# Group-norm statistics as single fp32r matmuls, and sums of y and x on GpSimd in other pieces and at other times

## The chip, the cores and the metric

The kernel runs on one core of one Trainium2 chip. The metric is the device time of one execution in microseconds, lower is better.

## The reference

For each of 16 images x (1024 channels, 32 x 32 = 1024 positions), with 512 inner channels:

```
t, p, g = Wt x, Wp x, Wg x                      # 1x1 convolutions, 1024 -> 512 channels
att[o]  = sum over the image of a_o p^o g       # o = 0, 1, 2 (Taylor terms of an RBF kernel)
y       = sum over o of att[o] a_o t^o
z       = Wz y                                  # 512 -> 1024 channels
out     = (z - mean(z)) / sqrt(var(z) + 1e-5) * gn_w + gn_b + x
```

Mean and variance are over a whole image (channels and positions).

## The kernel before, in words

**Precision.** TensorE works in fp32r. Every fp32 operand is split into a high part (a cast on ScalarE, `x_hi`, `b_hi`, `y_hi`) and a low part (raw minus high, on VectorE, `x_lo`, `b_lo`, `y_lo`), and every product is three matmuls: hi x hi, hi x lo, lo x hi (`three_pass`, L361 to L363). All of them are 128 x 128 weights against 512 columns.

**Stage 1, p and g (up to 1234 us).** For each image the products with Wp and Wg are made with seven block products instead of eight (stages j = 0 to 6 of `pg_image`). The operands of some are sums of blocks: those of the weights (`a_sum`, VectorE, once, in image 0) and those of x. The sums of x are 512 columns wide, and GpSimd makes them (`b_sum`, L1196): first `R11 = R12 - R11` and `RT = R22 - R11` (in image 0 by VectorE, `first_b_sum`), then `R12 = R22 - R12` for four channel tiles (read by stage 3), then `RT = R21 - RT` for four (read by stage 5). In image 0 GpSimd starts the third group once all low parts of stage 2 are there (`b_lo_ready` at 12). In image 0 VectorE also makes the low parts of the weights (`a_split`, L780): those of stage 5, then of stage 4, behind stage 3's b splits. VectorE then reads the banks and multiplies p with g (`add_bank` L799, `times` L811). Stage 4 of TensorE waits for the first products of `times`.

**Stage 2, t, y and z.** The body for image b runs in this order on TensorE: `t_group(b, 1)` (second half of the columns, 8 channel tiles k, four banks each, so 12 matmuls per k), `z_stage(b, 0)`, `t_group(b + 1, 0)`, then `z_stage(b, 1)` to `z_stage(b, 6)`. y is 512 channels in 4 blocks (Y11, Y12, Y21, Y22, each 128 x 2 x 512). Each z stage has 24 matmuls. Bodies of two images form a hardware loop (images 2 to 13); images 0, 1, 14 and 15 stand outside it.

- x for the t groups comes in pairs of channel tiles q = 0 to 3 (`load_x` on the SP queue, `split_x` on ScalarE L615 and on VectorE L919). There are two buffers, so the cast for q waits until TensorE has used q - 2. The order on ScalarE and VectorE between them is written by hand: for the next image's first half q = 1, q = 2, then one row of the last image's output (`scale` on VectorE L1018, `finish` on ScalarE L675), then the split of y for z stage 1, then q = 3, then the split for z stage 2, then three more rows.
- ScalarE writes u (`t_to_u`, L632), VectorE multiplies it with the bank (`u_to_w`, L927, counts `w_ready` up by one per tile of 512).
- GpSimd makes four sums of y per image (`y_sums`, L1222), each in one instruction of 2 x 512 columns: `Y11 = Y12 - Y11` (behind two tiles of w), `YT = Y22 - Y11` (behind four), `Y12 = Y22 - Y12`, and behind the y_lo of z stage 1 `YT = Y21 - YT`. ScalarE waits for `y_summed` before it casts them for z stages 1, 3, 4 and 5. For the last image GpSimd also makes the y_lo of the last three stages (L1257).

**Group norm of image b - 1, inside the body of image b.** VectorE reads the banks (`read_z` L958), takes `bn_stats` (L969) and `bn_aggr` (L978) into `mean_var` (per partition). Over partitions: `stat_means` (L404) is one fp32 matmul of `ones` with `mean_var` (2 columns), issued by TensorE behind channel tile k = 2 of `t_group(b, 1)`; `deviations` are three VectorE steps of one column (L983, L985, L987); `stat_squares` (L409) is a second fp32 matmul behind k = 4; `variance` (L993) is one step. GpSimd makes the factors from it (`channel_factors`, L1184 to L1192), and `scale` waits for them. `z_stage(b, 0)` waits for `st_step` before it writes the bank that held the sums.

## Time and profile before

| | |
|---|---|
| median of 3 runs | 2624.86 us (2623.23 to 2625.84) |
| profiled execution, its own time | 2623.92 us |
| its span in the trace | 2622.0 us |
| TensorE (PE) busy | 2553.6 us, 97%, 11202 matmuls |
| VectorE (DVE) busy | 1939.8 us, 74% |
| ScalarE (ACT) busy | 877.4 us, 33% |
| GpSimd (POOL) busy | 603.1 us, 23% |

The busy share of TensorE counts from the start of a matmul to its modelled end, and matmuls overlap: a matmul of 512 columns lasts 0.39 us in the records and the next one starts 0.23 us behind it. So single stalls are read from start to start in the timeline, and the waits from the view that says who waited for whom. PEld is the weight load of TensorE.

### The profile page before, as it was taken

The page shows a single profiled execution, that of the slowest core. Times are in us where ns is not written, and L with a number is a line of the kernel's source. Part 1 is how long each engine was busy: PE and PEld are TensorE (multiplying, and loading weights), DVE is VectorE, ACT ScalarE, POOL GpSimd, SP SyncE. Part 2 cuts the span into 40 slices and gives each one's busy share as a digit, 9 for nine tenths or more (in the row PEclk, how much of TensorE's full clock was granted, in tenths as well). Part 3 has the DMA queues.
Part 4 walks back from the last instruction along what each step waited for, and adds up shares of the span by engine and source line. Part 5 has one row for each costly group of instructions (what it writes and reads, how often), then busy time and mean ns, then how long its engine had stood idle before and what let it go on. Part 6 is the DMA issues. An engine that isn't in the chain of part 4 may idle for free.

```text
span 2622.0 us, 34240 instructions
## 1 busy us (share of the span) xinstructions
PE 2553.6 (97%) x11202; PEld 2097.6 (80%) x11202; DVE 1939.8 (74%) x2807; ACT 877.4 (33%) x1295; POOL 603.1 (23%) x392
## 2 busy tenths in 40 slices
PE   7999999999999999999999999999999999999995
PEld 5888888888888888888888788887888878788884
DVE  8776667777666777766778777877778667777777
ACT  4222222222222222223433433344333433344333
POOL 2332234333223334321101111011101111011102
PEclk9999999999999999999999999999999999999998
DMA  4111111111111111112324543355334543345334
GB/s 161 49 49 65 65 48 64 48 48 48 64 64 48 64 48 48 48 64 88 115 102 145 193 154 131 118 177 181 125 129 146 193 147 132 125 177 178 128 145 161
DMA packets 111386, 280.57 MB, mean 107 GB/s; under 512 B 7840, under 2 KB 7840, under 8 KB 111264
## 3 DMA queue, kind: packets, MB, share of 16 engines
q1 hardware_dynamic: 93984, 216.04, 24.7%
q10 hardware_dynamic: 17280, 62.92, 6.1%
q8 instruction: 74, 1.21, 0.2%
q14 instruction: 48, 0.39, 0.1%
HBM read 211.82 MB, written 67.11 MB: 106 GB/s over the span
## 4 chain that ended last, share of the span: by engine, by line
PE 81%; DVE 10%; issue 4%; ACT 3%; ACTq 0%; DMA 0%; POOL 0%; DVEq 0%; SPq 0%; POOLq 0%
PE bank_a L361 14%; PE bank_a L363 14%; PE bank_a L362 14%; PE bank_b L361 13%; PE bank_b L363 13%; PE bank_b L362 13%; DVE x_lo L919 2%; DVE stats L969 2%; DVE flat_t L811 1%; ACT x_hi L615 1%; DVE split_b L793 1%; DVE z_sb L958 1%; DVE fin L1018 1%; ACT fin L675 1%; ACT y_hi L655 0%
## 5 line engine op out<-in xcount | busy, mean ns | idle before, releaser
L793 DVE TENSOR_TENSOR split_b<-flat_t,split_b 128x512 fp32r<-128x512 f32 x448 | 405.3, 912 | 336.9 <-ACT split_b L539 336.9
L1196 POOL TENSOR_TENSOR flat_t<-flat_t 128x512 f32<-128x512 f32 x248 | 405.4, 1656 | 783.8 <-DVE split_b L793 760.3
L539 ACT CAST split_b<-flat_t 128x512 fp32r<-128x512 f32 x448 | 279.8, 625 | 876.3 <-PE bank_a L363 430.8
L361 PE MATMUL bank_a<-split_b,split_a 128*128 128x512 f32 x768 | 301.3, 392 | 10.2 <-DVE split_b L793 6.9
L361 PE MATMUL bank_b<-split_b,split_a 128*128 128x512 f32 x768 | 300.4, 391 | 5.2 <-DVE split_a L780 3.5
L362 PE MATMUL bank_a<-split_b,split_a 128*128 128x512 f32 x768 | 300.4, 391 | 0.0
L363 PE MATMUL bank_a<-split_b,split_a 128*128 128x512 f32 x768 | 300.2, 391 | 0.0
L362 PE MATMUL bank_b<-split_b,split_a 128*128 128x512 f32 x768 | 298.9, 389 | 0.0
L363 PE MATMUL bank_b<-split_b,split_a 128*128 128x512 f32 x768 | 298.9, 389 | 0.0
L919 DVE TENSOR_TENSOR x_lo<-x_raw,x_hi 128x1024 fp32r<-128x1024 f32 x128 | 216.7, 1693 | 92.3 <-ACT x_hi L615 92.2
L1222 POOL TENSOR_TENSOR y_raw<-y_raw 128x1024 f32<-128x1024 f32 x64 | 167.9, 2623 | 365.9 <-DVE y_raw L927 268.6
L615 ACT CAST x_hi<-x_raw 128x1024 fp32r<-128x1024 f32 x128 | 135.1, 1056 | 343.6 <-PE bank_a L363 180.6
L811 DVE SCALAR_TENSOR_TENSOR flat_t<-flat_t 128x512 f32<-128x512 f32 x192 | 239.0, 1282 | 0.1
L655 ACT CAST y_hi<-y_raw 128x512 fp32r<-128x512 f32 x224 | 128.2, 621 | 265.7 <-PE bank_a L363 128.3
L361 PE MATMUL bank_b<-x_hi,w_hi 128*128 128x512 f32 x512 | 201.8, 394 | 11.6 <-DVE x_lo L919 11.5
L361 PE MATMUL bank_a<-x_hi,w_hi 128*128 128x512 f32 x512 | 201.5, 394 | 8.3 <-DVE x_lo L919 8.3
L675 ACT ACTIVATE fin<-fin,shift_b 128x1024 f32<-128x1024 f32 x120 | 138.6, 1155 | 190.0 <-DVE fin L1018 164.1
L1184 POOL TENSOR_TENSOR st<-st 128x1 f32<-128x1 f32 x16 | 8.9, 556 | 834.4 <-DVE st L993 834.4
L363 PE MATMUL bank_a<-x_hi,w_lo 128*128 128x512 f32 x512 | 199.6, 390 | 0.0
L363 PE MATMUL bank_b<-x_hi,w_lo 128*128 128x512 f32 x512 | 199.5, 390 | 0.0
L362 PE MATMUL bank_b<-x_lo,w_hi 128*128 128x512 f32 x512 | 199.4, 389 | 0.0
L362 PE MATMUL bank_a<-x_lo,w_hi 128*128 128x512 f32 x512 | 199.4, 389 | 0.0
(121 smaller groups left out, 4899.7 us busy)
## 6 DMA issues: line engine op xcount, KB each, us to landing
x_raw<-in_x_dram SPq DMA_DIRECT2D x132, 512.0 KB, 3.7
flat_t<-in_x_dram SPq DMA_DIRECT2D x61, 1024.0 KB, 4.9
fin<-in_x_dram SPq DMA_DIRECT2D x120, 512.0 KB, 5.2
out_dram<-fin ACTq DMA_DIRECT2D x116, 512.0 KB, 3.5
flat_t<-in_x_dram SPq DMA_DIRECT2D x4, 512.0 KB, 9.4
flat_t<-in_wpg_t_dram SPq DMA_DIRECT2D x4, 512.0 KB, 10.2
z_sb<-in_wt_t_dram SPq DMA_DIRECT2D x4, 512.0 KB, 5.2
z_sb<-in_wz_t_dram SPq DMA_DIRECT2D x4, 512.0 KB, 6.6
```

Of the source, the lines that this page charges most:

```text
L361: nc.tensor.matmul(bank, hi_w, hi_x, start=first, stop=False, skip_group_check=resumed)
L362: nc.tensor.matmul(bank, hi_w, lo_x, start=False, stop=False, skip_group_check=resumed)
L363: return nc.tensor.matmul(bank, lo_w, hi_x, start=False, stop=last, skip_group_check=resumed)
L539: nc.scalar.copy(b_hi[:, k, :], flat_t[:, 4 * B_FROM[j] + k, :]).then_inc(b_hi_ready, 1)
L615: nc.scalar.copy(x_hi[:, at:at + 2, :], x_raw[:, q % 2, :, :]).then_inc(x_hi_ready, 1)
L655: nc.scalar.copy(y_hi[:, slot, :], y_from(j, odd)[:, k, :]).then_inc(y_hi_ready, 1)
L675: nc.scalar.activation(row, row, ACT.Identity, bias=shift_b[:, m:m + 1]).then_inc(fin_done, 1)
L793: nc.vector.tensor_tensor(b_lo[:, k, :], flat_t[:, 4 * B_FROM[j] + k, :], b_hi[:, k, :].bitcast(FP32), ALU.subtract).then_inc(b_lo_ready, 1)
L811: nc.vector.scalar_tensor_tensor(out=tmp_b[:, n, :], in0=p_in, scalar=1.0, in1=g_in, op0=ALU.mult, op1=ALU.mult, accum_out=att_part[:, ord ...
L919: nc.vector.tensor_tensor(x_lo[:, at:at + 2, :], x_raw[:, q % 2, :, :], x_hi[:, at:at + 2, :].bitcast(FP32), ALU.subtract).then_inc(x_lo_r ...
L1196: nc.gpsimd.tensor_tensor(d, i0, i1, op).then_inc(b_summed, 1)
L1222: nc.gpsimd.tensor_tensor(dst, in0, in1, ALU.subtract).then_inc(y_summed, 1)
```

## The change

Three edits.

1. **Statistics.** `ones` and the two-column operands become fp32r. The value to be summed (mean, then variance plus squared deviation) is split into a high and a low column of `st_split` (`split_stat`: a copy and a subtraction on VectorE, each behind a wait). One fp32r matmul then sums both columns, and the next VectorE step adds the two results: `deviations` in the step that was there, `variance` with one step more. `ones_r` is copied once at the start. Before, the second column of each matmul was not used (the mean of the variances, and a column of zeros).
2. **Sums of y.** Each of the four is made in two instructions of 512 columns (k = 0, 1), each with waits for its own k only. The casts of ScalarE wait for their own block.
3. **Sums of x in image 0.** The third group starts once the first low part of stage 2 is there (`b_lo_ready` at 9 instead of 12). The fourth group waits for the low parts of the weights of stages 5 and 4 (`a_lo_ready` at 24).

```diff
--- before.py
+++ after.py
@@ -139,6 +139,8 @@
         alpha2 = sb("alpha2", [P, NB, 3])
         coef = sb("coef", [P, NB, 3])
         ones = sb("ones", [P, P])
+        ones_r = sb("ones_r", [P, P], FP32R)
+        st_split = sb("st_split", [P, 4], FP32R)
         wz_rowsum = sb("wz_rowsum", [P, MZ])
         z_bias = sb("z_bias", [P, MZ])
         stats = sb("stats", [P, MZ * NH, 6])
@@ -213,6 +215,9 @@
         mv_ready = sem("mv_ready")
         st_step = sem("st_step")
         st_summed = sem("st_summed")
+        st_hi_ready = sem("st_hi_ready")
+        st_lo_ready = sem("st_lo_ready")
+        ones_ready = sem("ones_ready")
         rstd_ready = sem("rstd_ready")
         shift_ready = sem("shift_ready")
         ab_ready = sem("ab_ready")
@@ -229,7 +234,7 @@
         block = ctx.enter_context(nc.Block())
 
         LAST = NB - 1
-        ST_STEPS = 4
+        ST_STEPS = 5
 
 
         @block.sync
@@ -400,13 +405,14 @@
 
             def stat_means(b, bank):
 
-                pe.wait_ge(mv_ready, b + 1)
-                nc.tensor.matmul(bank[:, 0:2], ones[:, :], mean_var[:, :], start=True, stop=True).then_inc(st_summed, 1)
+                pe.wait_ge(ones_ready, 1)
+                pe.wait_ge(st_lo_ready, 2 * b + 1)
+                nc.tensor.matmul(bank[:, 0:2], ones_r[:, :], st_split[:, 0:2], start=True, stop=True).then_inc(st_summed, 1)
 
             def stat_squares(b, bank):
 
-                pe.wait_ge(st_step, ST_STEPS * b + 3)
-                nc.tensor.matmul(bank[:, 2:4], ones[:, :], st[:, 3:5], start=True, stop=True).then_inc(st_summed, 1)
+                pe.wait_ge(st_lo_ready, 2 * b + 2)
+                nc.tensor.matmul(bank[:, 2:4], ones_r[:, :], st_split[:, 2:4], start=True, stop=True).then_inc(st_summed, 1)
 
             def t_group(b, h, use, stat_bank=None):
 
@@ -644,7 +650,7 @@
                     elif j == 6:
                         act.wait_ge(w_ready, SET * (2 * b + 2))
                     else:
-                        act.wait_ge(y_summed, 4 * b + {1: 2, 3: 3, 4: 1, 5: 4}[j])
+                        act.wait_ge(y_summed, 8 * b + {1: 2, 3: 4, 4: 0, 5: 6}[j] + k + 1)
                     if k == 0:
 
                         if isinstance(b, int) and STAGES * b + at < 2:
@@ -976,22 +982,38 @@
                     dve.wait_ge(ab_ready, b)
                 dve.sem_inc(dve_waited, 1)
                 nc.vector.bn_aggr(mean_var[:, :], stats[:, :, :].rearrange("p a b -> p (a b)")).then_inc(mv_ready, 1)
+                dve.wait_ge(mv_ready, b + 1)
+                if not (isinstance(b, int) and b == 0):
+                    dve.wait_ge(st_summed, 2 * b)
+                split_stat(b, 0, mean_var[:, 0:1])
+
+            def split_stat(b, n, raw):
+
+                hi, lo = st_split[:, 2 * n:2 * n + 1], st_split[:, 2 * n + 1:2 * n + 2]
+                nc.vector.tensor_copy(hi, raw).then_inc(st_hi_ready, 1)
+                dve.wait_ge(st_hi_ready, 2 * b + n + 1)
+                nc.vector.tensor_tensor(lo, raw, hi.bitcast(FP32), ALU.subtract).then_inc(st_lo_ready, 1)
 
             def deviations(b, at):
 
                 dve.wait_ge(st_summed, 2 * b + 1)
-                nc.vector.tensor_scalar(st[:, 1:2], banks[at][0][:, 0:1], -1.0 / P, None, ALU.mult).then_inc(st_step, 1)
+                nc.vector.tensor_scalar(st[:, 1:2], banks[at][0][:, 0:1], banks[at][0][:, 1:2], -1.0 / P,
+                                        ALU.add, ALU.mult).then_inc(st_step, 1)
                 dve.wait_ge(st_step, ST_STEPS * b + 1)
                 nc.vector.tensor_scalar(st[:, 2:3], mean_var[:, 0:1], st[:, 1:2], None, ALU.add).then_inc(st_step, 1)
                 dve.wait_ge(st_step, ST_STEPS * b + 2)
                 nc.vector.tensor_scalar(st[:, 3:4], st[:, 2:3], st[:, 2:3], mean_var[:, 1:2],
                                         ALU.mult, ALU.add).then_inc(st_step, 1)
+                dve.wait_ge(st_step, ST_STEPS * b + 3)
+                split_stat(b, 1, st[:, 3:4])
 
             def variance(b, at):
 
                 dve.wait_ge(st_summed, 2 * b + 2)
-                nc.vector.tensor_scalar(st[:, 5:6], banks[at][0][:, 2:3], 1.0 / P, EPS,
-                                        ALU.mult, ALU.add).then_inc(st_step, 1)
+                nc.vector.tensor_scalar(st[:, 4:5], banks[at][0][:, 2:3], banks[at][0][:, 3:4], 1.0 / P,
+                                        ALU.add, ALU.mult).then_inc(st_step, 1)
+                dve.wait_ge(st_step, ST_STEPS * b + 4)
+                nc.vector.tensor_scalar(st[:, 5:6], st[:, 4:5], EPS, None, ALU.add).then_inc(st_step, 1)
 
             def bias(b):
 
@@ -1029,6 +1051,8 @@
             def az_sum(dst, in0, in1, op):
                 nc.vector.tensor_tensor(dst, in0, in1, op).then_inc(az_summed, 1)
 
+            dve.wait_ge(consts_ready, 1)
+            nc.vector.tensor_copy(ones_r[:, :], ones[:, :]).then_inc(ones_ready, 1)
             for k in range(KB):
                 dve.wait_ge(a_hi_ready, k + 1)
                 nc.vector.tensor_tensor(a_lo[0][:, k, :], a11_raw[:, k, :], a_hi[0][:, k, :].bitcast(FP32),
@@ -1171,7 +1195,6 @@
         def _(pool):
             for j in range(3):
                 nc.gpsimd.memset(alpha2[:, :, j:j + 1], ALPHA2[j])
-            nc.gpsimd.memset(st[:, 4:5], 0.0)
             nc.gpsimd.memset(st[:, 7:8], -0.5)
             nc.gpsimd.memset(ones[:, :], 1.0).then_inc(consts_ready, 1)
 
@@ -1198,7 +1221,7 @@
             def b_sums(b):
 
                 if isinstance(b, int):
-                    pool.wait_ge(b_lo_ready, KB * 3)
+                    pool.wait_ge(b_lo_ready, KB * 2 + 1)
                 else:
                     for k in range(KB):
                         pool.wait_ge(b_landed[R12], 16 * b + 16)
@@ -1210,6 +1233,8 @@
                 for k in range(KB):
                     pool.wait_ge(b_summed, 16 * b + 8)
                     b_sum(R12, R22, R12, k, ALU.subtract)
+                if isinstance(b, int):
+                    pool.wait_ge(a_lo_ready, KB * A_ORDER.index(4) + KB)
                 for k in range(KB):
                     pool.wait_ge(b_landed[R21], 16 * b + 16)
                     pool.wait_ge(b_lo_ready, KB * (STAGES * b + 1) + k + 1)
@@ -1218,21 +1243,25 @@
             b_sums(0)
             with pool.Fori(1, NB) as b:
                 b_sums(b)
-            def y_sum(dst, in0, in1):
-                nc.gpsimd.tensor_tensor(dst, in0, in1, ALU.subtract).then_inc(y_summed, 1)
+            def y_sum(dst, in0, in1, k):
+                nc.gpsimd.tensor_tensor(dst[:, k, :], in0[:, k, :], in1[:, k, :], ALU.subtract).then_inc(y_summed, 1)
 
             def y_sums(b, odd):
 
-                pool.wait_ge(w_ready, SET * (2 * b + 1) + 2)
-                pool.wait_ge(y_lo_ready, KZ * STAGES * b + KZ)
-                y_sum(Y11[odd], Y12, Y11[odd])
-                pool.wait_ge(w_ready, SET * (2 * b + 2))
-                pool.wait_ge(y_summed, 4 * b + 1)
-                y_sum(YT, Y22, Y11[odd])
-                pool.wait_ge(y_summed, 4 * b + 2)
-                y_sum(Y12, Y22, Y12)
-                pool.wait_ge(y_lo_ready, KZ * (STAGES * b + z_order(b).index(1) + 1))
-                y_sum(YT, Y21[odd], YT)
+                for k in range(KZ):
+                    pool.wait_ge(w_ready, SET * (2 * b + 1) + k + 1)
+                    pool.wait_ge(y_lo_ready, KZ * STAGES * b + k + 1)
+                    y_sum(Y11[odd], Y12, Y11[odd], k)
+                for k in range(KZ):
+                    pool.wait_ge(w_ready, SET * (2 * b + 1) + KZ + k + 1)
+                    pool.wait_ge(y_summed, 8 * b + k + 1)
+                    y_sum(YT, Y22, Y11[odd], k)
+                for k in range(KZ):
+                    pool.wait_ge(y_summed, 8 * b + k + 1)
+                    y_sum(Y12, Y22, Y12, k)
+                for k in range(KZ):
+                    pool.wait_ge(y_lo_ready, KZ * (STAGES * b + z_order(b).index(1)) + k + 1)
+                    y_sum(YT, Y21[odd], YT, k)
 
             y_sums(0, 0)
             pool.wait_ge(consts_ready, 1)
```

## Rows read from the trace of the kernel before

**Rows 1.** The page: TensorE's busy time, and the shares of the chain.

```profile
PE 2553.6 (97%) x11202; PEld 2097.6 (80%) x11202; DVE 1939.8 (74%) x2807; ACT 877.4 (33%) x1295; POOL 603.1 (23%) x392
...
PE 81%; DVE 10%; issue 4%; ACT 3%; ACTq 0%; DMA 0%; POOL 0%; DVEq 0%; SPq 0%; POOLq 0%
```

**Rows 2.** Waits of TensorE, whole span: who waited for whom, us, times, longest.

```profile
PE bank_b L361 <- DVE x_lo L919: 11.5, 8, 1.8
PE bank_a L404 <- DVE mean_var L978: 10.1, 6, 6.4
PE bank_a L361 <- DVE x_lo L919: 8.3, 7, 1.5
...
PE bank_a L361 <- DVE y_lo L934: 1.4, 1, 1.4
```

**Rows 3.** Timeline of TensorE: start, us, instruction, [idle before <- releaser].

```profile
1798.49 0.39 PE L361 MATMUL bank_b<-x_hi,w_hi 128*128 128x512 f32 x1
...
1816.59 0.50 PE L361 MATMUL bank_b<-x_hi,w_hi 128*128 128x512 f32 x1 [1.62 <-DVE x_lo L919]
```

**Rows 4.** Timeline of VectorE, the same stretch, an image of the second stage.

```profile
1797.13 2.70 DVE L927 TENSOR_TENSOR y_raw<-bank_b,y_raw 128x512 f32<-128x512 f32 x4 [3.88 <-ACT y_raw L632]
1800.07 2.08 DVE L919 TENSOR_TENSOR x_lo<-x_raw,x_hi 128x1024 fp32r<-128x1024 f32 x1 [0.25 <-ACT x_hi L615]
1805.22 2.75 DVE L919 TENSOR_TENSOR x_lo<-x_raw,x_hi 128x1024 fp32r<-128x1024 f32 x1 [3.06 <-ACT x_hi L615]
1807.88 1.27 DVE L1018 SCALAR_TENSOR_TENSOR fin<-z_sb,scale_a,fin 128x1024 f32<-128x1024 f32 x1
...
1813.18 3.36 DVE L919 TENSOR_TENSOR x_lo<-x_raw,x_hi 128x1024 fp32r<-128x1024 f32 x1 [0.18 <-ACT x_hi L615]
```

**Rows 5.** Timeline of GpSimd, the same stretch: the four y sums.

```profile
1798.66 8.22 POOL L1222 TENSOR_TENSOR y_raw<-y_raw 128x1024 f32<-128x1024 f32 x3 [11.55 <-DVE y_raw L927]
1813.07 2.39 POOL L1222 TENSOR_TENSOR y_raw<-y_raw 128x1024 f32<-128x1024 f32 x1 [6.19 <-DVE y_lo L934]
```

**Rows 6.** By line: durations in ns, least/median/greatest, first and last start.

```profile
L919 DVE TENSOR_TENSOR x_lo<-x_raw,x_hi x128: 1215/1224/3385, 1238.1 to 2540.8; 128x1024 fp32r<-128x1024 f32 x128
...
L1222 POOL TENSOR_TENSOR y_raw<-y_raw x64: 2385/2408/3392, 1290.8 to 2565.0; 128x1024 f32<-128x1024 f32 x64
...
L1196 POOL TENSOR_TENSOR flat_t<-flat_t x248: 1283/1730/5893, 39.2 to 1188.6; 128x512 f32<-128x512 f32 x124
```

**Rows 7.** TensorE at a statistics matmul, and two weight loads (groups by shape).

```profile
1694.36 0.28 PE L404 MATMUL bank_b<-mean_var,ones 128*128 128x2 f32 x2
...
1694.81 0.39 PE L362 MATMUL bank_a<-x_lo,w_hi 128*128 128x512 f32 x1
...
L362 PEld LDWEIGHTS bank_b<-x_lo,w_hi 128*128 128x128 f32 x512 | 96.2, 188 | 19.2
...
L404 PEld LDWEIGHTS bank_b<-mean_var,ones 128*128 128x128 f32 x16 | 3.0, 188 | 0.7
```

**Rows 8.** Timeline of VectorE at the same place: bn_aggr and the deviation steps.

```profile
1693.20 0.59 DVE L978 BATCH_NORM_AGGREGATE mean_var<-stats 128x2 f32<-128x96 f32 x1 [0.18 <-DVE stats L969]
...
1695.10 0.21 DVE L985 TENSOR_SCALAR st<-mean_var,st 128x1 f32<-128x1 f32 x1
1695.35 0.27 DVE L987 TENSOR_SCALAR st<-st,mean_var 128x1 f32<-128x1 f32 x1
```

**Rows 9.** Image 0: timelines of VectorE and of TensorE.

```profile
51.84 5.78 DVE L780 TENSOR_TENSOR split_a<-flat_t,split_a 128x512 fp32r<-128x512 f32 x4
57.55 2.48 DVE L780 TENSOR_TENSOR split_a<-sums_a,split_a 128x512 fp32r<-128x512 f32 x4
...
63.21 0.47 PE L361 MATMUL bank_a<-split_b,split_a 128*128 128x512 f32 x1 [3.17 <-DVE flat_t L811]
...
65.08 0.63 PE L361 MATMUL bank_a<-split_b,split_a 128*128 128x512 f32 x1
```

**Rows 10.** Last image: timeline of TensorE.

```profile
2572.60 0.47 PE L361 MATMUL bank_b<-y_hi,wz_split 128*128 128x512 f32 x1 [2.47 <-DVE z_sb L958]
```

## The prediction, on record before the changed kernel ran

> **What bounds it now.** I read the busy table first: TensorE is busy 2553.6 of 2622.0 us with 11202 matmuls, 0.228 us each, and the chain that ended last is TensorE for 81% [rows 1]. Some 68 us are therefore not matmuls; only what shortens those, or removes matmuls, can help. Next the waits of TensorE [rows 2]: x_lo of VectorE is the largest, 8 + 7 waits, 19.8 us; then mean_var, 10.1 us in 6 waits. One more, 3.17 us, stands in image 0 [rows 9]. Then the order of time. I listed the start-to-start distances over the span. In the second stage every image from 1 to 14 has one x_lo wait, at the seventh channel tile (k = 6) of the first-half t group of the next image. One example is the matmul at 1816.59, idle 1.62 us before [rows 3]. After a wait the first matmul also takes 0.50 instead of 0.39 us [rows 3].
>
> What holds x_lo: its split takes 1.22 us alone but up to 3.39 [rows 6]. In this image the three splits of x last 2.08, 2.75 and 3.36 us [rows 4], each while GpSimd runs a y sum [rows 5]. The first y sum starts at 1798.66 and takes 2.39 alone, so ends at 1801.07; the first split ends at 1802.15, 1.08 later. The three sums end at 1806.88, the second split at 1807.97: 1.09 later. The fourth sum ends at 1815.46, the third split at 1816.54, again 1.08. So a VectorE operation with two SBUF inputs waits until the GpSimd instruction is over, then runs; and it gets in between two GpSimd instructions (8.22 for three sums is 3 x 2.39 plus one split). The product at 1797.13, with one input in PSUM, is not held: 2.70 for four [rows 4].
>
> **The y sums in blocks of 512.** Each of the four sums becomes two instructions. Alone a 512 sum takes 1.28, a 1024 sum 2.39 [rows 6]: 0.17 more per sum, 0.7 per image, on an engine busy a quarter of the time: nothing by itself.
> - Start: the first block needs the first product tile, not two. Products are 0.67 apart, so it starts at 1797.95 instead of 1798.66, 0.7 earlier. Six blocks at 1.25 (the pitch of such blocks in a row) and one split of 1.08 let in between end at about 1806.5 instead of 1806.9. The second split ends some 0.4 earlier, and with it the row of scale (1807.88), ScalarE's finish, and the x_hi that it does behind that. The third split could be issued at 1812.75.
> - The fourth sum: its first block starts behind the first of the two y_lo, waits for the second, and runs 1812.3 to 1813.5. The split then goes in: it ends near 1814.6 instead of 1816.54. TensorE is due there at 1798.49 + 72 x 0.2266 = 1814.8 [rows 3]. The wait closes, with 0.2 us to spare. The average of the 14 waits is 1.3, so this image is one of the harder ones.
> - Size: 19.8 us less about 1.0 for the one wait at the start of the stage, where no y sum runs, is 18.8; with 0.16 + 0.11 of restart (the start after the release, and 0.50 for 0.39) for 14 waits, 22.6 us. For the 0.25 that variance is later (below) I leave 0.1 per image: **-21**. Bounds: no relief if VectorE had to let both blocks pass (-7, from the 0.4 of the start), all of it -22.6.
> - What is late next: the products of the next image need ScalarE's finish of three rows, which moves only 0.8 earlier, since the next y_lo is held by the second block. In the same image the product for the first bank of the t group is ready at 1797.8 and TensorE starts it at 1798.49 [rows 3, 4]: 0.7 to spare, of which 0.25 goes. I price it at nothing and keep up to 0.5 per image in the range.
>
> **The statistics.** Per image two fp32 matmuls of two columns become two fp32r ones. In the trace each fp32 one is a pair of records; from the pair at 1694.36 to the second matmul behind it are 0.45 us [rows 7], 0.22 more than the usual step. One record instead of two should leave about half, since one short matmul still doesn't cover the next weight load: 0.1 x 32 = **-3.2**; bounds 0 and -7. The weight load of the fp32 pair takes 188 ns and that of the fp32r matmuls 188 ns [rows 7]: nothing to gain there. The Trainium skill ("TensorE: Matmul & The Clock Gate", section "Weight-path perf modes — Fast Weight Load (FWL) and DoubleRow") says the fast load is on for 128 weights of any type but fp32. By that the new load could be up to four times shorter and the sum 4.5 us lower, an estimate; the trace, with equal loads for both types, speaks against it.
>
> In exchange mean_var passes two VectorE steps of one column, each behind a wait. Such steps start 0.20 to 0.25 apart [rows 8]: 0.46. Where TensorE already waits for mean_var (the five images at which the loops turn over: 10.1 less the 6.4 of the last is 3.7 us) it adds fully: 5 x 0.46 = **+2.3**. In the other ten mean_var is done at 1693.79 and its matmul starts at 1694.36 [rows 7, 8]: 0.57 to spare, 0.1 after; **+0.5** for the closer ones. Behind it on VectorE stand z_bias and the x_lo of k = 4, needed 2.7 us after the matmul and taking 1.4. The second split (0.45) feeds a matmul at a fixed place, two channel tiles (5.4 us) on. The extra step of variance (0.2 to 0.25) moves the factors on GpSimd, the scale rows and ScalarE's finish; that is the 0.25 above. At the end of the program all of it is on the path: 0.46 + 0.46 + 0.2 = **+1.1**. The copy to ones_r and its wait are covered by the landing of the first weights, which VectorE awaits anyway; without that cover they would cost some 0.2. The memset that goes is covered in the same way. SP issues nothing new.
>
> **Image 0.** TensorE waits 3.17 at 63.21 for VectorE's products, and then eight matmuls take 0.63 instead of 0.39 [rows 9], 0.43 apart (512 columns at 1.2 GHz, the lower of the engine's two levels): 1.6 us. In the whole execution I find such slow matmuls only behind the longest waits (another eight behind 2.47 us [rows 10]), not behind those of 1.6. VectorE is late because four splits took 5.78 where the four behind took 2.48 [rows 9], with GpSimd's second group of x sums between them. That group now waits until those splits are done, and meets the b splits of stage 4 instead, of which two (0.5 each) lie ahead of the awaited product; its results are needed only after 65. So 3.3 less 1.0 of the wait goes. GpSimd's first group starts at about 35.5 instead of 39.16. Its first sum took 5.89 [rows 6]; if that is a first-use cost it is now over earlier, and three waits on stage 3 (1.6) go; if it is VectorE's unbroken row of splits, it stays, or the sums fall between splits that stage 3 awaits and cost up to 1.5. Together, with the slow matmuls gone: -2.4 to -7.5, taken **-5**.
>
> **Last image.** TensorE waits 2.47 us for z_sb there, ahead of the matmul at 2572.60 [rows 10], with the same slow matmuls behind it; and it has two shorter waits on y_lo, the longer 1.4 [rows 2]. VectorE's operations are held by 1024 sums four times. Blocks start 0.7 earlier and hold half as long each, but in this crowd the total stays: **-1.5**, between +1 and -5.
>
> **Sum.** -21 - 3.2 + 2.8 + 1.1 - 5 - 1.5 = -26.8 against the profiled execution, 2623.9: 2597. The median of the runs is 0.9 higher: 2598.
>
> **Rivals.**
> - *Half the relief* (0.2): the chain finish, y_hi, x_hi, x_lo has only 0.2 to spare, so a few tenths of delay leave waits of 0.5 to 0.9, or the late products take their place. For it: all operations of that chain are back to back. 14 x 0.7 = 10 less gained: 2608.
> - *The port gives nothing* (0.08): the second block follows so closely that VectorE gets its turn only after both. Against it: the split let in between the first and second sum [rows 4, 5]. 14 us less gained: 2612.
> - *The change does not do what it says* (0.02): the 512 blocks are merged or the fp32r matmul is two records again. Then only image 0 and the waits count: 2618 to 2622.
> - *Slower* (0.04): on GpSimd, in the y sums. A 512 sum has a median of 1.73 in the first stage where the two engines alternate [rows 6]. If six blocks cost that, 10.4 instead of 8.2, the second split and all behind it come later; it decides once the x_lo wait grows by over 0.4 us per image, since the other terms give 5.8. At +1.4 each, 14 x 1.4 = 19.6 less 5.8: 2639. Against it: alternation needs VectorE to want the port at each block, and it has two splits there.
> - *Forecast*, 0.66: 2598.
>
> **Range.** Forecast with its bounds 2588 to 2603; with both weaker rivals up to 2612. A measurement can tell some 0.2%, 5.2 us. Faster by more: 0.92; within: 0.04; slower: 0.04.
>
> **What would show it.** TensorE's waits on x_lo in the second stage under 3 us; x splits of at most 2.4 us; one matmul record instead of two per statistic, and 0.34 instead of 0.45 to the second matmul behind it; mean_var waits near 6 us without the last; image 0 without slow matmuls. Wrong if the x_lo waits stay above 0.7 each, if waits on the products (L927) appear, or if mean_var waits show in all images.

## The result

The changed kernel takes 2591.61 us, median of 4 runs (2590.84 to 2591.77), against 2624.05 us (2622.76 to 2625.84) for the kernel before on the same chip: ratio 0.9875, 95% interval 0.9858 to 0.9892. That is 32.4 us faster, some 6 us more than the sum of the prediction, and the time is inside its range. The spans of the profiled executions, 2622.0 and 2589.6 us, differ by the same 32.4.

### The profile page after: what moved, and what is told of

Read it like the earlier page. It is cut to its first block, busy times and chain, and to the rows that moved or that the text cites. A ratio compares the mean times of both kernels' runs of the same rounds, so it can differ in the third digit from the quotient of the medians.

```text
span 2589.6 us, 34413 instructions
## 1 busy us (share of the span) xinstructions
PE 2544.3 (98%) x11170; PEld 2092.8 (81%) x11170; DVE 1938.1 (75%) x2888; ACT 876.4 (34%) x1295; POOL 640.5 (25%) x455
## 4 chain that ended last, share of the span: by engine, by line
PE 92%; DVE 5%; ACT 1%; issue 0%; POOL 0%; ACTq 0%; DVEq 0%; POOLq 0%
PE bank_a L366 16%; PE bank_b L366 15%; PE bank_a L368 15%; PE bank_a L367 15%; PE bank_b L367 15%; PE bank_b L368 15%; DVE flat_t L817 1%; DVE split_b L799 1%; DVE fin L1040 0%; DVE flat_t L805 0%; DVE split_a L786 0%; DVE y_lo L940 0%; DVE x_raw L1040 0%; DVE z_sb L964 0%; ACT fin L681 0%
## 5 line engine op out<-in xcount | busy, mean ns | idle before, releaser
L1247 POOL TENSOR_TENSOR y_raw<-y_raw 128x512 f32<-128x512 f32 x128 | 205.5, 1636 | 331.0 <-DVE y_raw L933 254.7
L925 DVE TENSOR_TENSOR x_lo<-x_raw,x_hi 128x1024 fp32r<-128x1024 f32 x128 | 178.3, 1393 | 84.9 <-ACT x_hi L621 84.8
L940 DVE TENSOR_TENSOR y_lo<-y_raw,y_hi 128x512 fp32r<-128x512 f32 x218 | 164.8, 774 | 48.4 <-ACT y_hi L661 48.4
```

The source lines that it names most:

```text
L925: nc.vector.tensor_tensor(x_lo[:, at:at + 2, :], x_raw[:, q % 2, :, :], x_hi[:, at:at + 2, :].bitcast(FP32), ALU.subtract).then_inc(x_lo_r ...
L940: nc.vector.tensor_tensor(y_lo[:, slot, :], raw[:, k, :], y_hi[:, slot, :].bitcast(FP32), ALU.subtract).then_inc(y_lo_ready, 1)
L1247: nc.gpsimd.tensor_tensor(dst[:, k, :], in0[:, k, :], in1[:, k, :], ALU.subtract).then_inc(y_summed, 1)
```

## The profile after

The page of the changed kernel: the busy table, two instruction queues, the shares of the chain, and one of the costliest groups (busy and mean ns, then the engine's idle time before it).

```profile
PE 2544.3 (98%) x11170; PEld 2092.8 (81%) x11170; DVE 1938.1 (75%) x2888; ACT 876.4 (34%) x1295; POOL 640.5 (25%) x455
...
q8 instruction: 28, 0.46, 0.1%
q14 instruction: 49, 0.40, 0.1%
...
PE 92%; DVE 5%; ACT 1%; issue 0%; POOL 0%; ACTq 0%; DVEq 0%; POOLq 0%
...
L925 DVE TENSOR_TENSOR x_lo<-x_raw,x_hi 128x1024 fp32r<-128x1024 f32 x128 | 178.3, 1393 | 84.9 <-ACT x_hi L621 84.8
```

TensorE has 32 records fewer (11202 to 11170, [rows 1]): one for each statistics matmul. The chain is TensorE for 92% where it was 81%, and the split of x_lo takes 178.3 us in all, 1393 ns on average where one alone takes 1224 [rows 6]. The waits of TensorE (who waited for whom: us, times, longest) say what left it:

```profile
...
PE bank_a L410 <- DVE st_split L995: 6.9, 1, 6.9
PE bank_b L366 <- DVE z_sb L964: 3.5, 1, 3.5
...
PE bank_b L366 <- DVE split_b L799: 2.6, 1, 2.6
PE bank_a L415 <- DVE st_split L995: 1.3, 1, 1.3
PE bank_a L366 <- DVE y_lo L940: 1.1, 1, 1.1
PE bank_b L366 <- DVE x_lo L925: 1.0, 1, 1.0
PE bank_a L366 <- DVE flat_t L817: 0.6, 1, 0.6
```

Of 15 waits on x_lo [rows 2] only the one at the start of the stage is left. Of six waits on mean_var [rows 2], now waits on `st_split` of L410, only the last image's is left. New is a wait of 2.6 us on `split_b`, in image 0.

**The sum of y and the split of x.** This is an image of the second stage in the changed kernel; first GpSimd, then VectorE, then TensorE at the matmul that used to wait [rows 3 to 5].

```profile
1785.28 9.53 POOL L1247 TENSOR_TENSOR y_raw<-y_raw 128x512 f32<-128x512 f32 x6 [10.68 <-DVE y_raw L933]
1799.21 3.92 POOL L1247 TENSOR_TENSOR y_raw<-y_raw 128x512 f32<-128x512 f32 x2 [4.39 <-DVE y_lo L940]
```

```profile
1787.36 1.55 DVE L925 TENSOR_TENSOR x_lo<-x_raw,x_hi 128x1024 fp32r<-128x1024 f32 x1 [0.24 <-ACT x_hi L621]
1792.44 1.23 DVE L925 TENSOR_TENSOR x_lo<-x_raw,x_hi 128x1024 fp32r<-128x1024 f32 x1 [3.53 <-ACT x_hi L621]
1793.59 2.31 DVE L1040 SCALAR_TENSOR_TENSOR fin<-z_sb,scale_a,fin 128x1024 f32<-128x1024 f32 x1
1798.43 1.29 DVE L940 TENSOR_TENSOR y_lo<-y_raw,y_hi 128x512 fp32r<-128x512 f32 x2 [2.54 <-ACT y_hi L661]
1799.91 2.06 DVE L925 TENSOR_TENSOR x_lo<-x_raw,x_hi 128x1024 fp32r<-128x1024 f32 x1 [0.18 <-ACT x_hi L621]
```

```profile
1802.03 0.49 PE L366 MATMUL bank_b<-x_hi,w_hi 128*128 128x512 f32 x1
1802.37 0.39 PE L367 MATMUL bank_b<-x_lo,w_hi 128*128 128x512 f32 x1
```

The three splits last 1.55, 1.23 and 2.06 us instead of 2.08, 2.75 and 3.36. The third ends at 1801.97; its matmul starts at 1802.03. The view lists no wait, and there is no slack either: the matmul lasts 0.49 and the next starts 0.34 behind it, as behind a wait [rows 3].

**The ledger.** Five distances between matmul starts split the whole execution. Each value is the difference of two start times of the timeline; the last column ends at the span. Image 0: from the 121st to the 401st matmul of 512 columns. Stage 2: from the matmul on image 0's mean to that on image 14's; the next column ends at that on image 15's.

| kernel | 121st matmul starts | image 0 | to the first mean | stage 2 | to the last mean | to the end |
|---|---|---|---|---|---|---|
| before | 41.13 | 70.92 | 1246.2 | 1178.21 | 66.19 | 19.3 |
| changed | 41.66 | 68.48 | 1245.9 | 1148.36 | 66.15 | 19.1 |
| y blocks only | 41.49 | 69.38 | 1246.0 | 1155.59 | 66.54 | 18.8 |
| statistics only | 41.40 | 70.98 | 1246.1 | 1171.81 | 66.75 | 19.6 |
| x sums only | 40.96 | 68.50 | 1245.9 | 1177.53 | 66.17 | 19.4 |
| changed, old start | 40.66 | 67.01 | 1246.0 | 1148.40 | 66.17 | 19.1 |
| before + memsets | 41.19 | 69.39 | 1246.1 | 1174.40 | 66.11 | 19.4 |
| before + matmuls | 41.37 | 70.99 | 1246.0 | 1177.55 | 64.55 | 19.3 |
| changed + memsets | 41.86 | 68.52 | 1245.9 | 1148.33 | 67.35 | 19.1 |
| changed + matmuls | 41.53 | 68.49 | 1245.8 | 1148.28 | 67.26 | 19.1 |
| fourth sum whole | 41.59 | 68.47 | 1246.0 | 1165.42 | 66.23 | 19.4 |
| first sums whole | 41.37 | 68.52 | 1246.1 | 1154.68 | 65.12 | 19.0 |
| old start, no statistics edit | 41.61 | 67.04 | 1246.0 | 1151.53 | 65.42 | 18.8 |

Of the 32.4 us, 29.9 come from stage 2, 2.4 from image 0 and 0.3 each from between and from the end; the start of the program took 0.5 more (it varies by 1 us among these kernels, and the last image by up to 1.2 between kernels with the same edits: changed, changed + memsets, changed + matmuls). Inside stage 2, going through the same matmuls in both traces: the 14 places with an x_lo wait, each with the matmul before and behind, give 21.9; the five turns of the hardware loop give 5.0; the statistics matmuls themselves give 2.6; the rest is scattered.

## The experiments

### Each edit by itself

Three kernels are the kernel before with one edit of the three; the fourth is the changed kernel with the start of image 0's x sums as it was:

```
y blocks only     before + y_sum(..., k), its waits, and ScalarE's waits for y_summed
statistics only   before + split_stat, ones_r, st_split and the fp32r matmuls
x sums only       before + both waits of b_sums
changed, old start:
-                    pool.wait_ge(b_lo_ready, KB * 2 + 1)
+                    pool.wait_ge(b_lo_ready, KB * 3)
```

Y blocks only.

> The kernel before with the y sums in blocks alone; statistics and x sums as before. Theory P (GpSimd's long instructions hold the splits of x): the 14 x_lo waits at k = 6 of the t group go, about -21 to -22 us; the mean_var waits at the loop turns are another matter. Theory L (those waits come from a gap of 1.2 us on VectorE at the turn of its loop, set by where its code lies): VectorE's and TensorE's instructions are the same as before here, so the gap and the five waits of 0.6 to 1.1 us stay; total 2602. Rival B (VectorE is late at the turn because the y sums held it earlier): gap and waits go with the blocks; total 2597. If the port is not the cause: within 5 us of 2624.

Measured: 2600.3 us, ratio 0.9914 (0.9897 to 0.9930). Stage 2 falls by 22.6 us. The 14 waits on x_lo are gone, and those on mean_var at the loop turns stay, 2.95 us in five instead of 3.7:

```profile
PE bank_a L404 <- DVE mean_var L978: 9.4, 6, 6.4
...
PE bank_b L361 <- DVE x_lo L919: 1.0, 1, 1.0
```

Statistics only.

> The kernel before with the fp32r statistics alone. 32 matmuls fewer: about -3 us. Theory L: VectorE's code and TensorE's code differ in length here as in the changed kernel, so the gap at the turn goes, and with it the five waits: 2616. Rival B: the gap stays, and each of the five waits grows by 0.46 for the two split steps: about 2624. The x_lo waits stay in both.

Measured: 2619.96 us, ratio 0.9986 (0.9977 to 0.9996). Stage 2 falls by 6.4 us although the x_lo waits become longer:

```profile
PE bank_b L366 <- DVE x_lo L925: 12.2, 8, 1.9
PE bank_a L366 <- DVE x_lo L925: 9.3, 7, 1.6
...
PE bank_a L410 <- DVE st_split L995: 6.9, 1, 6.9
```

21.5 against 19.8 us [rows 2]: 0.64 more at the first of the 14 places (0.33 to 0.97), 0.22 at the last and 0.04 to 0.09 at the others. The prediction had set aside 0.1 per image for the later factors; that the extra step of variance is the cause fits, but isn't followed through the chain. But the waits on mean_var at the loop turns are gone, where it had them grow.

X sums of image 0 only.

> The kernel before with the two edits on the x sums of image 0 alone. From the traces of before and after (the same matmul of image 1 starts 1.9 us earlier): about -2 us, 2622; TensorE waits about 2.5 us at stage 3 and below 1 us at stage 4, and the slow matmuls behind the wait at 63 us are gone. Nothing changes in the second stage.

Measured: 2620.7 us, ratio 0.9991 (0.9982 to 1.0001), so the times alone don't tell it from the kernel before. In the ledger image 0 takes 2.4 us less and stage 2 0.7 less.

The changed kernel with the old start.

> The changed kernel, but GpSimd's first x sums of image 0 start where they did before (all four low parts of stage 2), the later group stays late. Theory E (the early start is a loss, since four sums alternate with the VectorE splits that stage 3 needs, 1.1 us each): stage 3 starts near 47 instead of 49.9 us, and the awaited product of stage 4 near 60 to 61 instead of 62.6: 1 to 2.5 us faster than the changed kernel, 2589 to 2591 on a day of 2591.6. Rival F (the early start gains what the late group loses): 1 to 3 us slower.

Measured: 2589.5 us (2588.31 to 2590.47), ratio 0.9871 (0.9854 to 0.9887). Image 0 takes 67.01 us, 1.5 less than in the changed kernel. Of the 2.3 us between the two spans 1.0 is the start of the program; image 0, the edit's own share, is 1.5 (the rest of the ledger takes some of it back). That is less than the intervals tell apart, but the ledger shows where it lies: the six kernels with the early start take 68.47 to 68.52 us for image 0, the two with the late group and the old start 67.01 and 67.04. The two steps of the x sums therefore work against each other. In the changed kernel GpSimd starts at 35.87 and takes turns with VectorE's splits (first fence GpSimd, second VectorE), and TensorE waits for the last of them (third):

```profile
35.87 6.80 POOL L1219 TENSOR_TENSOR flat_t<-flat_t 128x512 f32<-128x512 f32 x4 [34.78 <-DVE split_b L799]
58.33 6.38 POOL L1219 TENSOR_TENSOR flat_t<-flat_t 128x512 f32<-128x512 f32 x4 [15.66 <-DVE split_a L786]
```

```profile
35.71 0.69 DVE L786 TENSOR_TENSOR split_a<-flat_t,split_a 128x512 fp32r<-128x512 f32 x1
36.31 1.80 DVE L799 TENSOR_TENSOR split_b<-flat_t,split_b 128x512 fp32r<-128x512 f32 x1
38.03 1.78 DVE L786 TENSOR_TENSOR split_a<-flat_t,split_a 128x512 fp32r<-128x512 f32 x1
...
53.36 2.49 DVE L786 TENSOR_TENSOR split_a<-flat_t,split_a 128x512 fp32r<-128x512 f32 x4
```

```profile
49.94 0.47 PE L366 MATMUL bank_b<-split_b,split_a 128*128 128x512 f32 x1 [2.55 <-DVE split_b L799]
```

Four splits take some 1.78 each where one alone takes 0.69. The other step does what was expected of it: the four splits at 53.36 take 2.49 where they took 5.78 [rows 9], and the wait of 3.17 at stage 4 is 0.6.

### Why the waits at the loop turns went

In the kernel before, VectorE has a gap at each turn of its stage-2 loop, between the statistics of one z stage and the reads of the next; in the changed kernel there is none at the same place. Timelines of VectorE, before and changed:

```profile
1766.88 2.47 DVE L969 BATCH_NORM_STATS2 stats<-z_sb 128x6 f32<-128x512 f32 x4
1770.53 2.73 DVE L958 SCALAR_TENSOR_TENSOR z_sb<-bank_a,z_bias,z_sb 128x512 f32<-128x512 f32 x4 [1.18 <-PE bank_a L363]
```

```profile
1755.15 2.46 DVE L975 BATCH_NORM_STATS2 stats<-z_sb 128x6 f32<-128x512 f32 x4
1757.52 2.71 DVE L964 SCALAR_TENSOR_TENSOR z_sb<-bank_a,z_bias,z_sb 128x512 f32<-128x512 f32 x4
```

The profile names TensorE as the releaser, but the last matmul into the first of these banks starts at 1767.63 and lasts 0.39, and VectorE's own work ends at 1769.35; the gap lasts until 1770.53. The read is the first thing in the loop's body (`read_z(b - 1, 6, ...)`). The five gaps, 1.18 to 1.71 us, stand at the turns alone; y blocks only has them too (1.12 to 1.53), statistics only has none. The statistics edit doesn't change these reads; it does change how long both engines' code is. TensorE's instruction queue, q8, also fell from 74 packets to 28. So two theories stood against each other: the place of VectorE's code, or that of TensorE's. Four kernels move one engine's code by instructions at the start of the program, and change nothing behind them:

```
VectorE's code moved, in the changed kernel and in the one before (64 memsets of one column):
+            for i in range(64):
+                nc.vector.memset(filler[:, i:i + 1], 0.0)
TensorE's code moved, likewise (16 small matmuls):
+            pe.wait_ge(consts_ready, 1)
+            for i in range(16):
+                nc.tensor.matmul(SET_B[3][:, 2 * i:2 * i + 2], ones[:, :], ones[:, 0:2], start=True, stop=True)
```

> The changed kernel with 64 one-column memsets of an unused tile ahead of VectorE's first work, which move the rest of VectorE's code by 64 instructions; their time lies in the 4 us in which VectorE waits for the first weights. Theory D (the gap at the turn depends on where VectorE's loop lies): a gap of about 1.2 us may come back at the turns, with five mean_var waits of 1.3 to 1.6 us, 2599. Theory T (it depends on where TensorE's loop lies): nothing changes, 2591 to 2593, and queue q8 moves 28 packets.

> The kernel before with the same 64 memsets on VectorE. Theory D: the gap at the turns may go, and with it 4.5 us, 2619. Theory T: gap, waits and the 74 packets of queue q8 stay, 2624.

> The kernel before with 16 small fp32 matmuls (64 instructions with their weight loads) ahead of TensorE's first work, into a bank that nobody reads before it is started anew. Theory T: TensorE's loop moves by 64 instructions against the blocks in which it is fetched; if that is enough, q8 falls from 74 to about 28 packets, VectorE's gap at the turns goes and the five waits with it: 2619. Theory D: nothing but up to 1 us at the start: 2624, gap and waits stay.

> The changed kernel with the same 16 small matmuls on TensorE. Theory T: the loop may lie across one block more again: q8 back near 74 packets, the gap of 1.2 us on VectorE back, and five mean_var waits of 1.1 to 1.6 us: 2599. If the move goes the harmless way, q8 stays at 28 or 29 and the time at 2592. Theory D: no gap, 2592.

| kernel | time, us | runs | ratio | gap at the turns | q8 packets | q14 packets |
|---|---|---|---|---|---|---|
| changed + memsets | 2592.66 | 2 | 0.9890 (0.9861 to 0.9919) | none | 28 | 74 |
| before + memsets | 2618.38 | 8 | 0.9984 (0.9973 to 0.9996) | none | 74 | 74 |
| before + matmuls | 2622.90 | 8 | 1.0003 (0.9992 to 1.0014) | 1.17 to 1.44 | 29 | 48 |
| changed + matmuls | 2592.02 | 2 | 0.9888 (0.9859 to 0.9916) | none | 29 | 49 |

The kernel before with memsets loses the gap and the five waits. The statistics matmuls at the five turns come 5.0 us earlier, as in the changed kernel; its stage 2 falls by only 3.8 us because eight matmuls behind an x_lo wait of 1.82 run 0.43 apart there (granted clock 0.51 from 1478.5 to 1482) and cost 1.6. With matmuls q8 falls to 29 packets, and gap and waits stay (waits of TensorE in that kernel):

```profile
PE bank_b L361 <- DVE x_lo L922: 11.4, 8, 1.8
PE bank_a L404 <- DVE mean_var L981: 10.1, 6, 6.4
```

So in the kernel before the place of VectorE's code decides, and TensorE's 46 further packets cost nothing that these runs show. In the changed kernel neither move brought the gap back, and no kernel here has the statistics edit together with the gap. That the edit took it away by its length, and not by its own steps on VectorE, is therefore the likely reading and not shown. The DMA view of the same stretch shows what comes at the turn. Here the kernel before with matmuls, 1766 to 1772 us in 40 slices of 0.15 us, then the changed kernel, 1753 to 1759:

```profile
DMA  0001000000000000000100000000000000010000
...
q14 instruction: 3, 0.02, 1.0%
```

```profile
DMA  0000000100020000000000000000001000000000
...
q14 instruction: 3, 0.02, 1.5%
```

Both fetch three packets of about 8 KB (0.40 MB in 49). With the gap they are 2.4 us apart each; they start at 1766.49, 1768.90 and 1771.29, and VectorE goes on at 1770.81, 1.9 us behind the second. At all 20 turns with a gap (five each in before, y blocks only, x sums only and before + matmuls) VectorE goes on 1.91 to 2.12 us behind the second packet, while the gap itself varies from 1.12 to 1.71. In the changed kernel the first two come 0.65 us apart (1754.15, 1754.80), and 2.7 us pass before the reads at 1757.52.

With the memsets there is no gap either (VectorE, before + memsets):

```profile
1765.84 2.46 DVE L970 BATCH_NORM_STATS2 stats<-z_sb 128x6 f32<-128x512 f32 x4
1768.22 2.71 DVE L959 SCALAR_TENSOR_TENSOR z_sb<-bank_a,z_bias,z_sb 128x512 f32<-128x512 f32 x4
```

Yet two packets next to this turn are 2.4 us apart, as in the kernel before (1765.12 and 1767.52), and q14 moves 74 packets in all instead of 48. The first lies 3.1 us ahead of the read at 1768.22, the second only 0.7. So neither the number of packets nor their distance makes the gap; what goes with it is a packet that starts some 2 us before VectorE goes on, ahead of its next work. This fits a fetch of instructions that VectorE waits for, where its loop's code lies badly against the pages. That q14 carries VectorE's code is seen from its packets, which rise with the memsets and not with the matmuls; whether other engines share it, the trace doesn't say. The Trainium skill ("Runtime: NRT & Kernel Launch", section "Instruction fetch mechanics") says that a taken branch to a page outside the two that are held has to fetch that page before it can go on; the packets and the 1.9 to 2.1 us agree with that, though it gives blocks of 16 KiB and q14 moves 8 KB at a time. Which page is missed I didn't establish.

### Which blocks matter

The changed kernel with whole instructions of 1024 columns again, in the fourth sum or in the first three:

```
fourth sum whole
-                for k in range(KZ):
-                    pool.wait_ge(y_lo_ready, KZ * (STAGES * b + z_order(b).index(1)) + k + 1)
-                    y_sum(YT, Y21[odd], YT, k)
+                pool.wait_ge(y_lo_ready, KZ * (STAGES * b + z_order(b).index(1) + 1))
+                whole_sum(YT, Y21[odd], YT)
first sums whole
-                for k in range(KZ):
-                    pool.wait_ge(w_ready, SET * (2 * b + 1) + k + 1)
-                    pool.wait_ge(y_lo_ready, KZ * STAGES * b + k + 1)
-                    y_sum(Y11[odd], Y12, Y11[odd], k)
+                pool.wait_ge(w_ready, SET * (2 * b + 1) + 2)
+                pool.wait_ge(y_lo_ready, KZ * STAGES * b + KZ)
+                whole_sum(Y11[odd], Y12, Y11[odd])
...
```

> The changed kernel with its fourth y sum of a body as one instruction of 1024 columns again; the first three stay in blocks. Theory P (the third split of x_lo waits for the end of the GpSimd instruction that it meets, and in the changed kernel that is one of 512 columns): the split now waits for one of 1024, so it ends some 0.75 us later where it has no slack (its end 1801.97, the matmul that needs it 1802.03): waits of about 0.5 to 0.75 us at the seventh splitting stage of most of 14 images, 8 to 14 us in all, 2600 to 2605 us. Rival S (what counts is only how early the chain of sums starts and how the first three overlap): no change, about 2592 us.

Measured: 2609.94 us, ratio 0.9950 (0.9933 to 0.9966), 18.3 us above the changed kernel; stage 2 has 17.1 of it. All 14 waits are back, 14.05 us, and 17.85 with the restarts. In the kernel before they were 18.9, and 22.7 with the restarts. GpSimd, VectorE and TensorE in an image of this kernel:

```profile
1805.96 2.40 POOL L1250 TENSOR_TENSOR y_raw<-y_raw 128x1024 f32<-128x1024 f32 x1 [5.06 <-DVE y_lo L940]
```

```profile
1804.52 1.29 DVE L940 TENSOR_TENSOR y_lo<-y_raw,y_hi 128x512 fp32r<-128x512 f32 x2 [2.54 <-ACT y_hi L661]
1806.00 3.45 DVE L925 TENSOR_TENSOR x_lo<-x_raw,x_hi 128x1024 fp32r<-128x1024 f32 x1 [0.18 <-ACT x_hi L621]
```

```profile
1809.50 0.50 PE L366 MATMUL bank_b<-x_hi,w_hi 128*128 128x512 f32 x1 [1.22 <-DVE x_lo L925]
```

The direction is that of theory P, the size is above its 8 to 14, and rival S (no change) is out. From the end of the second y_lo to the end of the split are 3.64 us (1805.81 to 1809.45), in the changed kernel 2.25 (1799.72 to 1801.97): 1.39 more, where the expectation had counted 0.75. The longer instruction alone is 1.11 of it (2.40 against 1.29); the other 0.28 comes from the start: the whole sum starts 0.15 behind the second y_lo, while the first block, issued at 1799.21, is ready when that y_lo ends at 1799.73 and is over 1.16 later.

> The changed kernel with the first three y sums of a body as single instructions of 1024 columns behind waits for both halves, and only the fourth in blocks. Theory P (the block size of the sum that holds the third split decides): the second split is held again and the chain starts about 0.7 us later, of which the third split, without slack, passes on 0.2 to 0.6 us in 14 images: +3 to +8 us, 2595 to 2600 us. Rival S (the first three sums decide): most of the waits for x_lo come back, 2605 to 2612 us. If the first three blocks are worth nothing: 2592 us.

Measured: 2597.85 us, ratio 0.9904 (0.9887 to 0.9920), 6.2 above the changed kernel and inside the 3 to 8 of theory P. Seven of the 14 waits are back, 0.28 to 0.73 us each, and at five more places the matmuls come 0.33 to 0.36 late without a listed wait. Rival S (most waits back, 2605 to 2612) is out. So the fourth sum in blocks carries some 17 us of stage 2 and the first three some 6; the two overlap a little, since together they are 22. This is VectorE in that kernel; the second split is held again (2.97), as before the change:

```profile
1794.61 2.97 DVE L925 TENSOR_TENSOR x_lo<-x_raw,x_hi 128x1024 fp32r<-128x1024 f32 x1 [2.92 <-ACT x_hi L621]
```

### The statistics without the gap

```
the changed kernel with the old start, less the statistics edit, and
+            for i in range(64):
+                nc.vector.memset(filler[:, i:i + 1], 0.0)
```

> The best version so far (the changed kernel with the old start of image 0's x sums, 2589.5 us) with the statistics as before the change (two-column fp32 matmuls, no split), and with 64 one-column memsets at the start of VectorE's code, which take the gap at VectorE's loop turns away as they did in the kernel before. So the statistics edit stands alone against none. Theory: no gap, no wait for x_lo, and the fp32 matmuls cost 0.07 to 0.1 us more at each of 32 places while the last image's chain is about 1 us shorter: about 2 us slower than the version with the edit, 2591 to 2592 us. Rival: equal or faster, 2589.5 us or less, in which case the statistics edit is worth nothing beyond the place that it gave to VectorE's code.

Measured: 2592.19 us (2591.14 to 2593.76), ratio 0.9882 (0.9865 to 0.9898), 2.7 us above the same kernel with the edit and without the memsets; the intervals of the ratios overlap, so the ledger has to tell. There the edit gives 3.1 us in stage 2 and costs 1.0 behind it (0.75 up to the last mean, 0.25 to the end); the remaining 1.0 of the spans is the start of the program. Of the 3.1 us 2.3 lie at the statistics matmuls. The theory's 2 us stands: with no gap in play, the statistics edit is worth about 2 us. What one fp32r matmul costs is read at one place of the changed kernel (TensorE):

```profile
1766.10 0.39 PE L368 MATMUL bank_b<-x_hi,w_lo 128*128 128x512 f32 x1
1766.32 0.23 PE L410 MATMUL bank_a<-st_split,ones_r 128*128 128x2 f32 x1
1766.41 0.47 PE L366 MATMUL bank_b<-x_hi,w_hi 128*128 128x512 f32 x1
1766.73 0.39 PE L367 MATMUL bank_b<-x_lo,w_hi 128*128 128x512 f32 x1
```

From the matmul before to the second behind are 0.63 us, where it was 0.69 (0.24 plus the 0.45 of [rows 7]), of which 0.41 lie behind the small one, where the prediction had 0.34; at the squares (L415) it is 0.58. Over 15 images: 0.06 and 0.11, 2.6 us.

## Why the prediction came out as it did

The time, 2591.6, lies in the range. The sum was 6 us too slow: one term had the wrong sign and is off by 7.8, and image 0 and the last image gave 4.1 less than they were to.

- **X_lo waits, -21: right.** The 14 places gave 21.9. The mechanism stands by the experiments: whole sums bring the waits back, 18.3 us for the fourth and 6.2 for the first three. No split of x lasts longer than 2.19 us (the prediction allowed 2.4). I had seen 0.2 us of slack; it was 0.06. The order of the middle was a little different: the second split isn't held at all, the scale row behind it is instead (2.31 where it takes 1.27 alone), and the fourth sum starts behind the first y_lo as worked out. Half the relief and no relief, two of the rivals, are out: no image kept a wait.
- **Statistics matmuls, -3.2: right in mechanism, 2.6 in stage 2.** One record took the place of two. The step behind shrank by 0.06 at the means (VectorE's value is nearly late there) and 0.11 at the squares. The weight loads beside `st_split` take 186 to 200 ns on average by group, as those of fp32 did (188), so nothing of the fast load is seen for fp32r. The Trainium skill ("TensorE: Matmul & The Clock Gate", section "Weight-path perf modes — Fast Weight Load (FWL) and DoubleRow") gives the fourfold speed for fp8 alone and no win for fp32; the prediction's estimate of 4.5 us took the fourfold as its bound.
- **Mean_var waits, +2.3 and +0.5: wrong in sign, -5.0.** This is the step that failed. I had taken the five waits at the loop turns as a fixed lateness of VectorE, to which 0.46 would be added. They were a gap of 1.2 to 1.7 us in VectorE's own stream, which the trace of before shows ahead of 1770.53, with a releaser that had been done for over 2 us; I had read the wait of TensorE and not what stood ahead of it on VectorE. With the edit the gap went. 64 memsets in the kernel before, which compute nothing for it, did the same and gave the same 5.0 us at these places, so the shift of VectorE's code is the likely reason (not shown for the edit itself, see above). With no gap, the added 0.46 fits into the slack. That this term helped the total was luck: the prediction had no reason for it.
- **End of the program, +1.1.** Before against changed the time from the last mean on is 0.3 less, and the wait for it 0.5 more: 0.2. Between the two kernels that differ by the edit (and the memsets) it is 1.0. The total fits the term, its parts less well: the wait for the last mean is 0.48 longer, as worked out, but behind it the program takes 0.25 more where 0.66 was counted, and 0.25 come at a wait on y_lo that the prediction didn't have. Before against changed, smaller gains in the last image hide some 0.8 of it; the last image varies by as much between kernels with the same edits.
- **Image 0, -5: too large, -2.4, at the bound.** The late start of the last group gained as worked out. The early start of the first I had left open between a gain of 1.6 and a loss of 1.5: it cost 1.5, since the sums fall between splits that stage 3 awaits. The 5.89 us of the first sum was VectorE's unbroken row of eight operations and no first use: started amid splits, four sums take 6.80 together. And 1.6 us of the term were slow matmuls, which are no fixed part of the kernel (below); the prediction tied them to the longest waits, and a wait of 1.82 had them too.
- **Last image, -1.5: nothing.** 66.15 against 66.19. A wait on y_lo is gone, and that on z_sb is 3.5 instead of 2.5.
- **Slower, by 512 sums at 1.73 each.** Six sums do take 9.53 us instead of 8.2 for three whole ones, 1.6 each. But the splits of x got shorter all the same, and the x_lo wait didn't grow.

The best version of those run is the changed kernel with the old start of image 0's x sums, 2589.5 us.

## What to carry to other kernels

Where two engines lock each other out for whole instructions, the length of the one instruction that the critical one meets is what counts: find it and cut that one; here the fourth sum alone carried most of the gain. Before a wait is priced, look at what stands ahead of its releaser: a gap that appears at each turn of a loop and whose releaser had long been done may come from where the loop's code lies, and then an edit to that engine's stream may take it away or bring it, so a control kernel that moves the code and does nothing else belongs beside each such edit. Two edits that are measured together can hide each other, as both steps of the x sums did; the distances between fixed matmuls add up where medians with 0.1% of noise don't.

## What the runs showed that I had not expected

- **The gap at VectorE's loop turn**: 1.1 to 1.7 us, ending 1.9 to 2.1 us behind an instruction packet of 8 KB in 20 of 20 places; in the kernel before, moving the code is enough to remove it. It cost 5.0 us at the five turns, both by the memsets in the kernel before and in the changed one's ledger.
- **Slow matmuls after a wait come and go.** After 3.2 us of waiting in image 0, matmuls run 0.43 us apart (1.2 GHz; granted clock 0.62 from 63.3 to 67.0) in the kernel before, in statistics only and in before + matmuls, but not in y blocks only nor in before + memsets, where the wait is the same. There the matmuls behind it are at full pace (granted clock 1.00 from 63 to 67; TensorE, before + memsets):

```profile
63.32 0.47 PE L362 MATMUL bank_a<-split_b,split_a 128*128 128x512 f32 x1 [3.19 <-DVE flat_t L812]
63.63 0.40 PE L363 MATMUL bank_a<-split_b,split_a 128*128 128x512 f32 x1
```

  Image 0 is 1.5 us shorter then (70.9 against 69.4 in the ledger). Nor is a long wait needed: before + memsets has eight of them behind the x_lo wait of 1.82 at 1477.27, where the kernel before waits 1.85 and keeps its pace. What decides, no run here shows. In the last image of the changed kernel they are there behind a wait of 3.52 (granted clock 0.57 from 2540 to 2544; TensorE):

```profile
2540.00 0.67 PE L366 MATMUL bank_b<-y_hi,wz_split 128*128 128x512 f32 x1 [3.52 <-DVE z_sb L964]
2540.47 0.63 PE L367 MATMUL bank_b<-y_lo,wz_split 128*128 128x512 f32 x1
```

- **Who is let in between.** In image 0 of the changed kernel VectorE's splits take turns with GpSimd's sums (1.78 us each, where a split alone takes 0.69). A row of operations without idle time does not always let a sum in: eight operations from 38.52 to 43.42 held the first sum of image 0 in the old start. The Trainium skill ("SBUF — State Buffer", section "SBUF: two separate sides") calls the shared port an exclusive lock for a whole instruction by whoever starts first; the held split of 3.45 us agrees with it, and so do the splits that take turns with the sums. Why the unbroken row let no sum in, while the splits in the changed kernel did, no run here settles.
